# Two expert chunks move from the merge stage to the edge stage, late experts are summed from on-chip memory, and 30 source-row gathers move into the sort

**Profile.** One profiled execution on the slowest core, in us unless ns is written; L12 is line 12 of the kernel. 1 busy time (PEld: TensorE's weight loads), 2 busy tenths in 40 slices (PEclk: granted clock), 3 DMA queues, 4 the chain that ended last, 5 costly groups with the idle time before them and its releaser, 6 DMA issues. The chain is left out here.

```text
span 6716.2 us, 62421 instructions
## 1 busy us (share of the span) xinstructions
PE 5543.9 (83%) x16500; PEld 2243.0 (33%) x16500; DVE 5067.6 (75%) x5317; ACT 3213.0 (48%) x5160; POOL 4359.6 (65%) x1714
## 2 busy tenths in 40 slices
PE   6788888887888888888888859998789778649997
PEld 2222222222222222222222214444657434314443
DVE  4888888888888888888888869998676444414566
ACT  5666666666666666766666632222001122113222
POOL 4888888888888888888888860000578777763000
PEclk8787887887877878878778769999789888879998
DMA  3434344444344444443444434110210122121798
GB/s 90 101 92 111 89 108 98 98 105 101 92 105 95 104 102 95 107 99 93 102 98 104 98 113 161 50 56 32 54 43 21 35 48 50 39 42 45 267 359 300
DMA packets 302630, 672.14 MB, mean 100 GB/s; under 512 B 123490, under 2 KB 138338, under 8 KB 295810
## 3 DMA queue, kind: packets, MB, share of 16 engines
q1 hardware_dynamic: 249218, 563.45, 32.4%
q10 hardware_dynamic: 19584, 73.41, 2.7%
q0 software_dynamic: 33536, 32.32, 2.3%
HBM read 252.85 MB, written 147.65 MB: 60 GB/s over the span
## 5 line engine op out<-in xcount | busy, mean ns | idle before, releaser
L857 DVE TENSOR_TENSOR_SCAN hb<-da,carry,hb 128x512 f32<-128x512 f32 x2048 | 2476.1, 1266 | 320.7 <-ACT da L1108 292.2
L769 POOL TENSOR_TENSOR hb<-delta_du_by_state,b_by_state 128x2048 f32<-128x2048 f32 x512 | 2309.6, 4532 | 188.7 <-PE psy L983 112.2
L1108 ACT ACTIVATE da<-delta_du_by_state,a_by_state 128x512 f32<-128x512 f32 x2048 | 1376.6, 684 | 620.3 <-DVE hb L857 601.0
L774 POOL TENSOR_TENSOR hb<-hb,c_by_state 128x2048 f32<-128x2048 f32 x224 | 1011.3, 4515 | 471.0 <-ACT carry L1122 471.0
L983 PE MATMUL psy<-hb,fold 128*32 128x512 f32 x4096 | 703.1, 766 | 624.8 <-DVE hb L840 546.9
L1207 PE MATMUL e_up<-e_xn,w 128*128 128x512 f32 x2048 | 1008.8, 619 | 97.7 <-DMA e_xn<-x_normed 95.8
L1225 ACT ACTIVATE e_hid<-e_up,b 128x512 f32<-128x512 f32 x512 | 350.8, 687 | 1530.4 <-PE e_up L1207 1530.3
L1216 PE MATMUL e_down<-e_hid,w 128*128 128x512 f32 x2048 | 965.7, 596 | 22.9 <-ACT e_hid L1225 22.9
L840 DVE TENSOR_TENSOR hb<-hb,c_spread 128x2048 f32<-128x2048 f32 x288 | 652.4, 2265 | 24.8 <-PE c_spread L965 24.3
L1341 POOL DMA_INDIRECT src_rows<-node_src,s_idx x512 | 550.9, 1076 | 156.0 <-issue 156.0
L1207 PEld LDWEIGHTS e_up<-e_xn,w 128*128 128x128 f32 x2048 | 401.0, 200 | 566.8 <-issue 529.7
(11 more groups left out here) (319 smaller groups left out, 6232.7 us busy)
## 6 DMA issues: line engine op xcount, KB each, us to landing
delta_du_by_state<-delta_du SPq DMA_DIRECT2D x2048, 128.0 KB, 2.4
early_expert_outputs<-e_y ACTq DMA_DIRECT2D x128, 512.0 KB, 2.9
y_in<-early_expert_outputs SPq DMA_DIRECT2D x32, 2048.0 KB, 25.2
b_by_state<-b_c_rows SPq DMA_DIRECT2D x128, 256.0 KB, 5.0
y_gates<-gates SPq DMA_DIRECT2D x32, 1024.0 KB, 20.9
x_in<-in_x SPq DMA_DIRECT2D x32, 512.0 KB, 3.6
c_by_state<-b_c_rows SPq DMA_DIRECT2D x128, 128.0 KB, 5.5
x<-in_x SPq DMA_DIRECT2D x32, 512.0 KB, 3.6
```

The lines of the kernel that those rows point to most:

```text
L769: g.tensor_tensor(hb[s % 4][:, :, :], rep[d % 2][:, :, 1, :], bt[par][:, gr:gr + 1, :].to_broadcast([P, QB, T]), ALU.mult).then_inc(dbu_ma ...
L774: g.tensor_tensor(hb[s % 4][:, :, :], hb[s % 4][:, :, :], ct[par][:, gr // 2:gr // 2 + 1, :].to_broadcast([P, QB, T]), ALU.mult).then_inc( ...
L857: v.tensor_tensor_scan(hb[s % 4][:, q, :], da[DA_OF[e]][:, :], hb[s % 4][:, q, :], carry[:, QB * d + q, gr:gr + 1], ALU.mult, ALU.add).the ...
L1108: f(da[DA_OF[e]][:, :], rep[d % 2][:, q, 0, :], ACT.Exp, scale=a_rep[:, QB * d + q, gr:gr + 1]).then_inc(da_made, 1)
```

**Timings so far.**

| what | before |
|---|---|
| time, median of 3 runs | 6715.78 us (6714.75 to 6724.28) |
| the profiled execution's own time | 6717.97 us |
| its span | 6716.2 us |
| TensorE busy | 5543.9 us (83%) |
| VectorE busy | 5067.6 us (75%) |
| ScalarE busy | 3213.0 us (48%) |
| GpSimd busy | 4359.6 us (65%) |
| DMA moved | 672.14 MB, mean 100 GB/s |

**Task.**

```python
x = x + mamba(ln_c(x))                      # (4, 256, 64, 64)
t = to_tokens(x); xn = ln_t(t)              # 16384 nodes x 256
# router: 1048576 edges + self loops, 4 heads x 4 experts
h = (xn @ W_gat).reshape(M, HEADS, NUM_EXPERTS)
e = leaky_relu(a_src[src] + a_dst[dst], 0.2)
ee = exp(e - segment_max(e, dst)[dst])
agg = segment_sum(h[src] * (ee / segment_sum(ee, dst)[dst])[:, :, None], dst)
scores = layernorm(agg).reshape(M, HEADS, NUM_EXPERTS).mean(1)
w = softmax(top_k(scores, 2))               # gates, zero for the other two experts
# experts, each 256 -> 512 -> 256
for ei in range(4):
    out = out + g[ei][..., None] * (gelu(xn @ W1[ei] + b1[ei]) @ W2[ei] + b2[ei])
t = t + out
```

**Patch.**

- The merge stage computes 6 late chunks, not 8. The two others follow the sixth unrolled edge chunk on TensorE and ScalarE, ahead of the loop over the remaining edge chunks (`MORE`).
- Late outputs stay in SBUF: two sets of four tiles, from which VectorE multiplies by the gates. They are not stored to DRAM or loaded again. ScalarE waits for VectorE's product of the chunk two earlier (`late_gated`) before it writes a set anew.
- An expert chunk's input is loaded from ScalarE's queue, right behind the last Gelu of the chunk two earlier, in place of loads from SyncE's queue spread over the stages.
- 30 of the 64 source-row gathers of edge chunk 0 are issued by GpSimd in the sort, once the sorted sources are stored and the first 8192 of them are loaded.

```diff
-IN_GATES, LATE = 4, 8
+IN_GATES, LATE, MORE = 4, 6, 2
 EARLY = CHUNKS - LATE
-assert BEFORE_EDGES + FIXED_CHUNKS + IN_GATES == EARLY
+assert BEFORE_EDGES + FIXED_CHUNKS + MORE + IN_GATES == EARLY
+ROWS_IN_SORT = 30
...
+class SourceRows:
+    def __call__(self, par, k):
+        index = bass.IndirectOffsetOnAxis(ap=self.s_idx[par][:, k:k + 1].bitcast(U32), axis=0)
+        self.nc.gpsimd.indirect_dma_start(self.rows[par][:, k, :], None, self.table, index).then_inc(self.gathered[par][k % 2], 16)
...
# sort_edges, SyncE
                     sp.dma_start(rows_of(src_dram), zi[:, 0:w]).then_inc(src_stored, 16)
+                    sp.wait_ge(src_stored, 16)
+                    sp.dma_start(s_idx[0][:, :], src_dram[0:CHUNK, :].rearrange("(p c) o -> p (c o)", p=P)).then_inc(idx_loaded[0], 16)
# sort_edges, GpSimd
+                pool.wait_ge(idx_loaded[0], 16)
+                for k in range(ROWS_IN_SORT):
+                    gather(0, k)
...
# EarlyExperts
-    def load(self, sp, c):
-        if c >= 2:
-            sp.wait_ge(self.gelu, (c - 1) * UNITS)
-        sp.dma_start(self.xn[c % 2][:, :, :], ...).then_inc(self.loaded[c % 2], 16)
+    def load(self, queue, c):
+        queue.dma_start(self.xn[c % 2][:, :, :], ...).then_inc(self.loaded[c % 2], 16)
...
-    def gelus(self, act, c, k):
+    def gelus(self, act, c, k, late_y=None, late_gated=None):
...
+            if k == UNITS - 1 and c + 2 < CHUNKS:
+                self.load(act, c + 2)
         if k >= LAG and (k - LAG) % FT == FT - 1:
             e = (k - LAG) // FT
             act.wait_ge(self.down, c * UNITS + (e + 1) * FT)
-            if c > 0:
+            y = late_y[c % 2][e] if late_y else self.y[e]
+            if late_y:
+                if c >= EARLY + 2:
+                    act.wait_ge(late_gated, (c - 2 - EARLY) * EXPERTS + e + 1)
+            elif c > 0:
                 act.wait_ge(self.y_stored[e], c * 16)
             for t in range(CT):
-                f(self.y[e][:, t, :], self.ps_down[t][:, :], ACT.Identity, ...).then_inc(self.y_out, 1)
+                f(y[:, t, :], self.ps_down[t][:, :], ACT.Identity, ...).then_inc(self.y_out, 1)
+            if late_y:
+                return
...
# attention, GpSimd
-                    for k in range(CW):
-                        g.indirect_dma_start(grow[par][:, k, :], ...).then_inc(gathered[par][k % 2], 16)
+                    for k in range(ROWS_IN_SORT if first and n == 0 else 0, CW):
+                        gather(par, k)
# attention, chunks(eng, run, more)
             for k in range(FIXED_CHUNKS):
                 run(k, k % 2)
+            if more:
+                more()
             with eng.Fori(FIXED_CHUNKS, n, 2) as c:
# attention, TensorE (ScalarE the same with early.gelus)
+                def more():
+                    for c in range(BEFORE_EDGES + FIXED_CHUNKS, BEFORE_EDGES + FIXED_CHUNKS + MORE):
+                        for k in range(UNITS + LAG):
+                            early.products(pe, c, k)
+                chunks(pe, run, more)
...
# merge_experts, SyncE
-                early.load(sp, EARLY)
...
-                    if late < LATE - 1:
-                        early.load(sp, EARLY + late + 1)
...
-                        if c >= EARLY:
-                            for e in range(EXPERTS):
-                                sp.wait_ge(early.y_stored[e], (c + 1) * 16)
                         sp.dma_start(gate[k][:, :, :], ...).then_inc(y_loaded[k], 16)
-                        sp.dma_start(y[k][:, :, :, :], y_dram[c:c + 1]...).then_inc(y_loaded[k], 16)
+                        if c < EARLY:
+                            sp.dma_start(y[k][:, :, :, :], y_dram[c:c + 1]...).then_inc(y_loaded[k], 16)
                         sp.dma_start(y_sum[k][:, :, :], chunk_of(tables["x2"], c)).then_inc(y_loaded[k], 16)
# merge_experts, VectorE
-                for m in range(CHUNKS):
-                    k, j = m % Y_RING, m // Y_RING
-                    dve.wait_ge(y_loaded[k], j * 48 + 48)
+                loads = [0] * Y_RING
+                for m, c in enumerate([c for _, merges in order for c in merges]):
+                    k = m % Y_RING
+                    loads[k] += 3 if c < EARLY else 2
+                    dve.wait_ge(y_loaded[k], loads[k] * 16)
                     for e in range(EXPERTS):
-                        v.tensor_tensor(y[k][:, e, :, :], y[k][:, e, :, :], gate..., ALU.mult).then_inc(y_gated, 1)
+                        from_expert = y[k][:, e, :, :]
+                        if c >= EARLY:
+                            dve.wait_ge(early.y_out, c * (CT * EXPERTS) + CT * (e + 1))
+                            from_expert = late_y[c % 2][e][:, :, :]
+                        product = v.tensor_tensor(y[k][:, e, :, :], from_expert, gate..., ALU.mult)
+                        product.then_inc(y_gated, 1)
+                        if c >= EARLY:
+                            dve.wait_ge(y_gated, m * EXPERTS + (e + 1))
+                            dve.sem_inc(late_gated, 1)
```

More of the change, by code:

```diff
@@ L77, in one_hot, with sort_edges @@
     return v.tensor_tensor(out, each, values[:, None, :, :].to_broadcast(shape), ALU.is_equal)
-def sort_edges(nc, edge_src, edge_dst, keys_dram, src_dram, dst_dram, placed_dram, repeats_dram, counts, leaf, bound, repeats, early, w):
+def sort_edges(nc, edge_src, edge_dst, keys_dram, src_dram, dst_dram, placed_dram, repeats_dram, counts, leaf, bound, repeats, early, w, s_idx, idx_loaded, gather):
     with ExitStack() as ctx:
@@ L183, in _ @@
                     sp.dma_start(per_lane[:, c:c + ZERO_W], zeros[:, :]).then_inc(placed_zeroed, 16)
-                for c in range(2, UNDER_ROWS):
-                    early.load(sp, c)
                 def run(net):
-                    early.load(sp, UNDER_ROWS)
                     sp.wait_ge(repeats_ready, 1)
@@ L197, in run @@
                         sp.dma_start(kept[:, :, 1, :], runs[:, :, 1, BLOCK // 2 - USED_KEPT:BLOCK // 2]).then_inc(repeats_stored, 16)
-                    for c in range(UNDER_ROWS + 1, IN_SORT):
-                        early.load(sp, c)
                     edges, w = net.width * P, net.width
@@ L1167, with __init__ @@
 assert sum(STEPS_AT) == (IN_SORT - UNDER_ROWS) * (UNITS + LAG)
+class SourceRows:
+    def __init__(self, nc, rows, s_idx, table, gathered):
+        self.nc, self.rows, self.s_idx, self.table, self.gathered = nc, rows, s_idx, table, gathered
+    def __call__(self, par, k):
+        index = bass.IndirectOffsetOnAxis(ap=self.s_idx[par][:, k:k + 1].bitcast(U32), axis=0)
+        self.nc.gpsimd.indirect_dma_start(self.rows[par][:, k, :], None, self.table, index).then_inc(self.gathered[par][k % 2], 16)
 class EarlyExperts:
@@ L1191, in load_weights @@
             sp.dma_start(t, d).then_inc(self.w_loaded, 16)
-    def load(self, sp, c):
-        if c >= 2:
-            sp.wait_ge(self.gelu, (c - 1) * UNITS)
-        sp.dma_start(self.xn[c % 2][:, :, :], self.xn2_dram[c:c + 1].rearrange("o p (c t) -> (o p) c t", c=CT)).then_inc(self.loaded[c % 2], 16)
+    def load(self, queue, c):
+        queue.dma_start(self.xn[c % 2][:, :, :], self.xn2_dram[c:c + 1].rearrange("o p (c t) -> (o p) c t", c=CT)).then_inc(self.loaded[c % 2], 16)
     def products(self, pe, c, k):
@@ L1228, in gelus, with attention @@
             act.wait_ge(self.down, c * UNITS + (e + 1) * FT)
-            if c > 0:
+            y = late_y[c % 2][e] if late_y else self.y[e]
[3 more added lines that the diff above has]
+            elif c > 0:
                 act.wait_ge(self.y_stored[e], c * 16)
             for t in range(CT):
-                f(self.y[e][:, t, :], self.ps_down[t][:, :], ACT.Identity, bias=self.b2[:, e * CT + t:e * CT + t + 1]).then_inc(self.y_out, 1)
+                f(y[:, t, :], self.ps_down[t][:, :], ACT.Identity, bias=self.b2[:, e * CT + t:e * CT + t + 1]).then_inc(self.y_out, 1)
+            if late_y:
+                return
             act.wait_ge(self.y_out, c * (CT * EXPERTS) + CT * (e + 1))
             act.dma_start(self.y_dram[c:c + 1, :, e * CT * T:(e + 1) * CT * T].rearrange("o p (c t) -> (o p) c t", c=CT), self.y[e][:, :, :]).then_inc(self.y_stored[e], 16)
-def attention(nc, keys_dram, src_dram, dst_dram, leaf, bound, repeats, tables, w, seg_dram, gates_dram, counts, early, placed_dram, repeats_dram):
+def attention(nc, keys_dram, src_dram, dst_dram, leaf, bound, repeats, tables, w, seg_dram, gates_dram, counts, early, placed_dram, repeats_dram, s_idx, idx_loaded, gathered, gather):
     with ExitStack() as ctx:
@@ L1254, in attention @@
         count1 = sb("count1", [P, NT])
-        s_idx, d_idx = pair("s_idx", [P, CW], I32), pair("d_idx", [P, CW], I32)
+        d_idx = pair("d_idx", [P, CW], I32)
         keys, prev = pair("keys", [P, CW], I32), pair("prev_keys", [P, CW], I32)
-        grow, arow = pair("src_rows", [P, CW, SRC_F]), pair("dst_rows", [P, CW, DST_F])
+        arow = pair("dst_rows", [P, CW, DST_F])
```

(65 more changed lines are left out.)

**After the run.** The kernel now needs 1.5% less time.

The kernel after the change took 6617.66 us (median of 4 runs, 6612.92 to 6620.5), the kernel before 6717.3 us on the same chip. The ratio is 0.9849, 95% interval 0.9832 to 0.9866: 1.5% faster, about 100 us. The profiled execution took 6612.92 us, with a span of 6611.1 us.

What follows compares the result with a forecast made beforehand. It took the merge as bound by TensorE, with DMA nearly as full, and the edge stage as paced by GpSimd's gathers. 6716 - 110 - 23 - 4 + 12 + 10 = 6601 us; predicted 6600 us, 6575 to 6630 in 8 cases of 10.

Steps and rivals of the forecast that it cites:

- Two chunks fewer in the merge: Merge stage, bound by TensorE at 55 us a chunk: two late chunks fewer take off 110 us.
- The first input of the merge being there already: Start of the merge: the first late input is already loaded, which saves 4 us.
- The edge stage: Edge loop: ends 10 us later, the 41 us from earlier gathers being used up by the moved chunks.
- 41 us gained by the earlier gathers: Edge stage, paced by GpSimd's gathers: thirty at 1.38 us each move into the sort, all edge chunks come 41 us earlier.
- The last edge chunk caught up: End of the edge loop: edge chunk 7 follows on the heels of chunk 6, and the loop ends 10 us later.
- the last but one starts some 60 us later: Edge chunk 6: its transposes wait behind 110 us of moved expert chunks, so it starts some 60 us later.
- the feared case: Moved chunks run at half clock, 220 us instead of 110, and the merge keeps its DMA time: about 6740 us.
- The 30 gathers: Sort: the moved gathers, 41 us, fit under the search there, 16 batches of 3.5 us.
- The gates: Gates' stage: keeps its length, no change in time.
- short tail of 16 us: Behind the merge: last product, four additions and a store from on-chip memory, about 16 us in place of 39, saving 23.
- the coupling to DMA: End of the merge: DMA's 346 us is no less than TensorE's 330; last sum and store behind it add 12 us.
- The bound: Merge after the change: 122 MB at 352 GB/s take DMA 346 us, no less than TensorE's 330.

**Why the prediction was right, and which of its terms were off.**

The main cause of the gain: the merge stage lost two of the eight expert chunks that TensorE worked through there, 331.5 us of TensorE in place of 441.4. The two were done in the edge stage, in and behind a stretch where TensorE had been idle; they cost 39.0 us there, and the gathers moved into the sort gave 31.5 of them back. The three parts hold each other up. With the two chunks put back into the merge alone, the kernel took 6651.3 us; with the gathers put back into the edge stage alone, 6649.5 us; with the late outputs sent through DRAM again alone, 6648.6 us; with all parts 6617.7 us, and before 6717.3 us. Each part undone by itself gives back about a third of the gain.

- Two chunks fewer in the merge were forecast at 110 us. The trace shows 109.9.
- The first input of the merge being there already was forecast at 4 us. TensorE's idle time ahead of the merge fell from 6.4 to 2.8 us.
- The edge stage was forecast to end 10 us later: 41 us gained by the earlier gathers, used up by the moved chunks. Counted from the end of the sort it ended 3 us later. With the gathers put back it took 31.5 us more, and with the two chunks put back 39.0 us less, so the two do cancel, as forecast. The sizes in it were off. The 41 us were 30 gathers at the mean of 1.38 us; but GpSimd took 1.60 us for each of the 34 gathers left in the first edge chunk, where 64 had taken 1.43 us each, so it was done with that chunk 35 us earlier and edge chunk 5 came 34 us earlier. The last edge chunk caught up by 60 us, where the forecast has some 50: it starts 27 us behind the last but one, in place of 87 us. That the last but one starts some 60 us later came out (58 us, or 63 us from the end of the sort).
- The moved chunks ran at a granted clock of 1.00, with TensorE busy just before them, and not at the 0.50 of the idle stretch, which was the feared case. So its time of 6740 us, which the terms of the sum do not add up to, was not put to the test.
- The 30 gathers were forecast to fit under the search of the sort. They began 55 us before the first gather behind the sort, and the sort took 2 us more at most.
- The gates were forecast to keep their length. Without the 3.6 us ahead of the merge they took 2.5 us less.
- The term that was most off is the end of the merge. The sum took 23 us off for a short tail of 16 us and added 12 us for the coupling to DMA, 28 us behind the last matmul. It was 51.1 us, longer than the 38.7 us before. The bound was seen, 346 us of transfer against 330 us of TensorE, and the last chunk that comes from DRAM was there 345 us after the merge began. The coupling term was mis-sized: it counted one sum and a store behind that load, 12 us, and 38 us follow it, since VectorE takes the chunks in a fixed order and the sums of the last two late chunks, those computed in the merge itself, stand behind: three sums of 10 to 11 us each in all, and a store. With 28 of the 32 loads of gates left out, 29 MB less, the tail fell to 14.6 us and the kernel took 6576.8 us; with the two chunks put back into the merge, where TensorE sets the end too, it was 14.7 us. So of the 110 us that TensorE saved in the merge some 36 us (51.1 less 14.6) stayed behind in the wait for transfers.

The 23 us too few in the tail were met by 7 us too many in the edge stage, 2.5 us in the gates, and 4.7 us by which this one execution reached the end of the sort earlier, as executions of the same stages do. That these errors partly cancel is luck; without it the forecast would have been some 14 us further off.

**What to carry to other kernels.**

When work is taken from an engine that fills a stage, look at what else is full there: here DMA, at a share of 0.88 to 0.96 beside a busy TensorE before the change, was the next bound, and behind its last load stood everything that is summed in order after it. Work moved into another engine's idle time is free only if what waits behind it, in the same engine's order, has slack; here some 32 of the 39 us that it cost came back from another part of the change. Read what a part is worth by undoing it alone, not from the time of its instructions: 110 us of matmuls were worth 34 us.

**What the runs showed of the hardware.**

The DMA engines moved 350 GB/s at a share of 0.97 in the merge of the kernel after, and 379 GB/s at 1.00 in the merge with the late outputs sent through DRAM again, so a rate read at a nearly full share, such as the 352 GB/s of the kernel before, is no ceiling for another mix. 25 MB more put the last load off by 53 us, not by the 70 us that the lower rate gave.
